# A fused attention kernel: fold, row terms and raw products in another order, tiny statistics products on ACT

## What was changed

Seven things change. Raw query products of the next image and its key/value transposes are issued interleaved (`MIX`) instead of one after the other. The pw query products wait for the taps of their own tile only. The row vectors (rstd times mean, rstd times row_v), t_b and row_c are made by ACT in tiny operations instead of the DVE, and their products use an A bank. x1 transposes, the vector products and the fold come ahead of the last two output weights, and the next image's denominators ahead of T instead of behind it. The eight row terms are spread over the units of T (`ROWS_AT`). `CARRY` (taps left for the image's own start) goes from 18 to 16, rstd sits behind 17 instead of 15 adds on GpSimd, and the lists of taps and products are set anew. The amount of convolution work is the same.

```diff
-CARRY = 18
+CARRY = 16
...
-TAPS_SCORES_PW, TAPS_DEN_PW, TAPS_SCORES_RAW, TAPS_DEN_RAW = 10, 4, 1, 0
-TAPS_Q_PW = (2, 3)
-TAPS_PROJ = (0, 1, 0, 0, 0, 0, 1, 2)
+TAPS_SCORES_PW, TAPS_DEN_PW, TAPS_SCORES_RAW, TAPS_DEN_RAW = 8, 3, 1, 0
+TAPS_Q_PW = (1, 4)
+TAPS_PROJ = (0, 1, 0, 0, 1, 0, 1, 2)
+TAPS_STAT = 3
 TAPS_HT = (0, 2, 0, 2)
-TAPS_FOLD = (1, 0)
-TAPS_T = (0, 2, 0, 1)
-TAPS_Q_RAW = (0, 1)
-TAPS_MAX = (2, 2, 2, 2, 2, 2, 0, 1, 0, 0)
-TAPS_ATT = (0, 0, 4, 4, 2, 2, 3, 5, 2, 1)
-
-LATES_PWKV = (2, 1, 0, 1, 0, 1, 0, 0)
-LATES_RAWKV = (3, 0, 0, 1, 6, 4, 5, 1)
-PRODUCTS_RAWKV = (0, 0, 0, 1, 0, 1, 0, 0)
+TAPS_FOLD = (0, 1)
+TAPS_T = (0, 1, 0, 1)
+TAPS_Q_RAW = (0, 0)
+TAPS_MAX = (2, 3, 2, 1, 3, 2, 3, 3, 2, 6)
+TAPS_ATT = (0, 0, 3, 4, 0, 2, 2, 4, 3, 2)
+
+LATES_PWKV = (2, 1, 0, 0, 1, 2, 0, 0)
+LATES_RAWKV = (2, 0, 2, 4, 8, 5, 9, 6)
+PRODUCTS_RAWKV = (0, 0, 0, 1, 0, 1, 0, 1)
 PRODUCTS_PWQ = 2
-PRODUCTS_RAWQ = (0, 0, 1, 1)
-PRODUCTS_KVT = (0, 0, 1, 0, 0, 1, 1, 1, 2)
-PRODUCTS_MB = 3
-PRODUCTS_X1 = (2, 1, 2, 0)
-PRODUCTS_X1T = (0, 2, 1, 0)
-PRODUCTS_FOLD = 1
-PRODUCTS_T = (1, 2, 0, 3)
-PRODUCTS_EXP = (2, 3, 4, 1, 1, 2, 1, 0, 0, 1)
-PRODUCTS_ATT = (1, 2, 2, 1, 1, 4, 3, 5, 0, 3)
-
-RSTD_AT = (15, 15)
-
-FIRST_TAPS = 65
+PRODUCTS_RAWQ = (0, 0, 0, 1)
+PRODUCTS_KVT = (0, 1, 0, 0, 0, 1, 1, 1, 1)
+PRODUCTS_MB = 5
+PRODUCTS_X1 = (3, 0, 2, 2)
+PRODUCTS_X1T = (0, 1, 0, 0)
+PRODUCTS_FOLD = 5
+PRODUCTS_T = (0, 2, 0, 3)
+ROWS_AT = (3, 3, 2, 0)
+PRODUCTS_EXP = (3, 2, 3, 1, 0, 3, 3, 6, 10, 2)
+PRODUCTS_ATT = (0, 3, 2, 1, 1, 6, 3, 8, 1, 5)
+
+RSTD_AT = (17, 17)
+
+FIRST_TAPS = 64
 
...
+A_TB = 2
+MIX = "qkkqkkqkkqkkk"
+DEN_AT = 3
...
+            if nx:
+                a_end = lay_out_mixed(b_ + 1, a_end)
...
-            a_end = lay_out(A_AT, [("x1t", A_X1T)], b_, a_end)
+            a_end = lay_out(A_AT, [("x1t", A_X1T), ("tb", A_TB), ("row", 1)], b_, a_end)
+            assert A_AT["row", b_] % A_BANKS >= T_PAIR
...
-            d_end = lay_out(D_AT, [("proj", D_PROJ), ("ht", D_HT), ("fold", 1), ("row", 1), ("t", D_T)], b_, d_end)
-            d_end = lay_out(D_AT, [("den_raw", nx), ("bc_raw", D_BC * nx)], b_ + 1, d_end)
+            d_end = lay_out(D_AT, [("proj", D_PROJ), ("ht", D_HT // 2), ("fold", 1), ("ht2", D_HT // 2)], b_, d_end)
+            d_end = lay_out(D_AT, [("den_raw", nx)], b_ + 1, d_end)
+            d_end = lay_out(D_AT, [("t", D_T)], b_, d_end)
+            d_end = lay_out(D_AT, [("bc_raw", D_BC * nx)], b_ + 1, d_end)
...
-                    if i == 0:
-                        pe.wait_ge(conv_dve, dve_count(b, DVE_TAPS))
+                    if h == 0:
+                        pe.wait_ge(conv_dve, dve_count(b, DVE_SEQ.index((t, NTAPS - 1)) + 1 if t not in SPLIT_TILES
+                                                       else DVE_TAPS))
...
-                if with_next:
-                    raw_qkv(b + 1, A_AT["raw_q", b + 1], Q_TILES)
-                denominators(D_AT["den_pw", b], D_AT["sc_pw", b], qp, A_AT["pwq", b] + A_PWQ)
-                if with_next:
-                    kv_transposes(b + 1)
+                units = MIX if with_next else ""
+                for n in range(max(len(units), DEN_AT + 1)):
+                    if n == DEN_AT:
+                        denominators(D_AT["den_pw", b], D_AT["sc_pw", b], qp, A_AT["pwq", b] + A_PWQ)
+                    if units[n:n + 1] == "q":
+                        raw_unit(b + 1, A_AT["st_pw", b] + 1 + n, Q_TILES, units[:n].count("q"))
+                    elif units[n:n + 1] == "k":
+                        kv_transposes(b + 1, units[:n].count("k"))
...
-                output_weights(b, 2)
-                output_weights(b, 3)
 
                 pe.wait_ge(x1_hi, D_PROJ * (b + 1))
                 for u in range(A_X1T):
@@ -633,38 +663,47 @@
                             mm = pe.transpose(dst[:, i * C + k * P:i * C + (k + 1) * P], x1[:, k, n:n + P], ident)
                     mm.then_inc(a_full, 1)
 
+                dst = a_slot(A_AT["tb", b])
+                pe.wait_ge(stat_products, b + 1)
+                for c in range(CK):
+                    for k in range(CK):
+                        mm = pe.matmul(dst[:, c:c + 1], fg[:, k, c * P:(c + 1) * P], rstd_mean[:, k:k + 1],
+                                       start=(k == 0), stop=(k == CK - 1))
+                for k in range(CK):
+                    mm = pe.matmul(dst[:, CK:CK + 1], rstd_mean[:, k:k + 1].to_broadcast([P, P]), row_v[:, k:k + 1],
+                                   start=(k == 0), stop=(k == CK - 1))
+                mm.then_inc(a_full, A_TB)
+
                 dst = d_slot(D_AT["fold", b])
+                pe.wait_ge(rstd_ready, CK * (b + 1))
                 for c in range(CK):
-                    pe.wait_ge(rstd_ready, CK * b + c + 1)
                     for k in range(CK):
                         mm = pe.matmul(dst[:, k * C + c * P:k * C + (c + 1) * P],
                                        stat_rstd[:, c:c + 1].to_broadcast([P, P]), ident, start=True, stop=True)
                 mm.then_inc(d_full, 1)
-                dst = d_slot(D_AT["row", b])
-                pe.wait_ge(stat_products, b + 1)
-                for c in range(CK):
-                    for k in range(CK):
-                        mm = pe.matmul(dst[:, NB + c:NB + c + 1], fg[:, k, c * P:(c + 1) * P], rstd_mean[:, k:k + 1],
-                                       start=(k == 0), stop=(k == CK - 1))
-                for k in range(CK):
-                    mm = pe.matmul(dst[:, NB + CK:NB + CK + 1], rstd_mean_v[:, k:k + 1].to_broadcast([P, P]), ones,
-                                   start=(k == 0), stop=(k == CK - 1))
-                for i in range(NB):
-                    for k in range(CK):
-                        mm = pe.matmul(dst[:, i:i + 1], x1[:, k, i * P:(i + 1) * P], rstd_v[:, k:k + 1],
-                                       start=(k == 0), stop=(k == CK - 1))
-                mm.then_inc(d_full, 1)
+                output_weights(b, 2)
+                output_weights(b, 3)
+                if with_next:
+                    denominators(D_AT["den_raw", b + 1], D_AT["sc_raw", b + 1], q_raw[:, (b + 1) % 2],
+                                 A_RQ[b + 1][-1] + 1)
+
+                terms = a_slot(A_AT["row", b])
+                blocks = 0
                 pe.wait_ge(d_free, D_AT["fold", b] + 1)
                 for u, (c, h) in enumerate(UNITS):
                     cols, m = slice(h * HALF, (h + 1) * HALF), slice(c * P, (c + 1) * P)
                     split_product(d_slot(D_AT["t", b] + u),
                                   [(fold_hi[:, k, m], fold_lo[:, k, m], hi[:, k, cols], lo[:, k, cols])
                                    for k in range(CK)]).then_inc(d_full, 1)
-                if with_next:
-                    denominators(D_AT["den_raw", b + 1], D_AT["sc_raw", b + 1], q_raw[:, (b + 1) % 2],
-                                 A_AT["raw_q", b + 1] + A_RAWQ)
-
-                pe.wait_ge(a_free, A_AT["x1t", b] + A_X1T)
+                    for i in range(blocks, blocks + ROWS_AT[u]):
+                        for k in range(CK):
+                            mm = pe.matmul(terms[:, i:i + 1], x1[:, k, i * P:(i + 1) * P], rstd_v[:, k:k + 1],
+                                           start=(k == 0), stop=(k == CK - 1))
+                        if i == NB - 1:
+                            mm.then_inc(a_full, 1)
+                    blocks += ROWS_AT[u]
+
+                pe.wait_ge(a_free, A_AT["row", b])
                 pe.wait_ge(d_free, D_AT["t", b] + CK)
                 energy(b, 0)
...
+                act.wait_ge(var_ready, CK * (b + 1))
+                act.wait_ge(rstd_ready, CK * (b + 1))
+                for c in range(CK):
+                    rstd = stat_rstd[:, c:c + 1]
+                    act.activation(rstd_v[:, c:c + 1], row_v[:, c:c + 1], ACT.Copy, scale=rstd)
+                    mm = act.activation(rstd_mean[:, c:c + 1], mv[:, c, 0:1], ACT.Copy, scale=rstd)
+                mm.then_inc(stat_products, 1)
+                act.wait_ge(a_full, A_AT["tb", b] + A_TB)
+                terms = a_bank(A_AT["tb", b])
+                for c in range(CK):
+                    act.activation(t_diff[:, c:c + 1], terms[:, c:c + 1], ACT.Identity, scale=-1.0, bias=u_b[:, c:c + 1])
+                act.activation(row_k, terms[:, CK:CK + 1], ACT.Identity, scale=-1.0, bias=row_c0).then_inc(a_free, A_TB)
+                act.wait_ge(a_free, A_AT["tb", b] + A_TB)
+                for c in range(CK):
+                    mm = act.activation(t_b[:, c:c + 1], t_diff[:, c:c + 1], ACT.Copy, scale=stat_rstd[:, c:c + 1])
+                mm.then_inc(t_bias_ready, 1)
                 act.wait_ge(fold_ready, b + 1)
                 act.activation(fold_hi[:], d_bank(D_AT["fold", b]).rearrange("p (k m) -> p k m", k=CK),
                                ACT.Copy).then_inc(fold_hi_ready, 1)
                 products(PRODUCTS_FOLD)
-                act.wait_ge(d_free, D_AT["row", b] + 1)
```

(128 more changed lines are left out.)

23 lines of the change are left out of this document (12 added, 11 removed).

## The program it belongs to

```python
h = moveaxis(x, 1, -1); q, k, v = h @ wq.T, h @ wk.T, h @ wv.T
qkv = moveaxis(concatenate([q, k, v], -1), -1, 1)
dw = conv(qkv, dw_kernel, 5x5, 'SAME', depthwise)
pw = conv(dw, pw_kernel, 1x1, groups=96)
f = concatenate([qkv, pw], 1).reshape(B, -1, 24, N)       # raw heads, pw heads
query, key_, value = relu(f[:, :, :8]), relu(f[:, :, 8:16]), f[:, :, 16:]
scores = einsum('bhdn,bhen->bhde', pad_ones(value), key_)
out = einsum('bhde,bhen->bhdn', scores, query)
out = out[:, :, :-1] / (out[:, :, -1:] + 1e-15)
x1 = conv(out, proj_kernel, 1x1) * inv + shift + x
...
norm = (x1 - mean) / sqrt(var + 1e-5)                     # over the image, per channel
F, G = f_w @ norm + f_b, g_w @ norm + g_b
attention = softmax(F.T @ G, -1)
H = h_w @ x1 + h_b
return o_w @ (H @ attention.T) + o_b + x1
```

## The kernel as it stood

| | before |
|---|---|
| median of 3 runs | 764.02 us (763.96 to 765.4) |
| profiled execution | 763.93 us, span 762.1 us |
| PE busy | 676.1 us (89%) |
| PEld busy | 501.4 us (66%) |
| DVE busy | 571.2 us (75%) |
| ACT busy | 457.2 us (60%) |
| POOL busy | 531.4 us (70%) |
| mean granted clock | 0.953 |
| the chain that ended last | PE 53%, DVE 20%, ACT 12%, POOL 9%, issue 3% |

### Its profile

One profiled execution on the slowest core, in us unless ns is written; L12 is line 12 of the kernel. 1 busy time (PEld: TensorE's weight loads), 2 busy tenths in 40 slices (PEclk: granted clock), 3 DMA queues, 4 the chain that ended last, 5 costly groups with the idle time before them and its releaser, 6 DMA issues.

```text
span 762.1 us, 8782 instructions
## 1 busy us (share of the span) xinstructions
PE 676.1 (89%) x3276; PEld 501.4 (66%) x3276; DVE 571.2 (75%) x694; ACT 457.2 (60%) x695; POOL 531.4 (70%) x248
## 2 busy tenths in 40 slices
PE   4999979988989999988988999898898975988998
PEld 3944448764857788655767887557577862376787
DVE  6999458996889979978699879978799884342221
ACT  4763447795468569784767777974676772122331
POOL 3469696796898999797789998796989974000000
PEclk9999977999999999999899999999899998797999
DMA  7000000001100000001100000000100000000000
GB/s 273 1 0 1 0 22 34 1 1 44 68 1 11 17 15 15 1 0 56 56 0 15 15 29 0 1 1 1 55 1 15 28 15 0 1 1 0 1 28 28
DMA packets 4938, 16.25 MB, mean 21 GB/s; under 512 B 800, under 2 KB 928, under 8 KB 3872
## 3 DMA queue, kind: packets, MB, share of 16 engines
q1 hardware_dynamic: 4896, 15.69, 5.5%
HBM read 11.50 MB, written 4.19 MB: 21 GB/s over the span
## 4 chain that ended last, share of the span: by engine, by line
PE 53%; DVE 20%; ACT 12%; POOL 9%; issue 3%; DMA 1%; POOLq 0%; SPq 0%; DVEq 0%; ACTq 0%
DVE ps L975 10%; PE ps L555 10%; POOL rows L1185 9%; PE ps L533 8%; PE ps L467 7%; PE ps L615 5%; ACT prod L788 4%; PE ps L566 3%; DVE small L1116 3%; PE ps L654 2%; PE ps L546 2%; PE ps L476 2%; PE ps L423 2%; PE ps L517 2%; PE ps L424 2%
## 5 line engine op out<-in xcount | busy, mean ns | idle before, releaser
L1185 POOL TENSOR_TENSOR conv<-conv,prod 128x930 f32<-128x930 f32 (+4 forms) x192 | 422.2, 2233 | 56.1 <-ACT prod L788 52.2
L975 DVE SCALAR_TENSOR_TENSOR ps<-raw,dw_sb,ps 128x960 f32<-128x960 f32 (+4 forms) x290 | 348.3, 1201 | 7.7
L788 ACT ACTIVATE prod<-raw,dw_sb 128x930 f32<-128x930 f32 (+4 forms) x228 | 245.8, 1139 | 10.5 <-POOL conv L1185 10.5
L555 PE MATMUL ps<-ht,pt 128*128 128x256 f32 x512 | 115.7, 380 | 1.6 <-ACT pt L909 1.6
L555 PEld LDWEIGHTS ps<-ht,pt 128*128 128x128 f32 x512 | 94.9, 190 | 14.0 <-ACT pt L909 2.4
L1185 POOL TENSOR_TENSOR rows<-rows,prod 128x930 f32<-128x930 f32 (+4 forms) x36 | 83.7, 2325 | 15.0 <-ACT prod L788 10.4
L900 ACT ACTIVATE rows<-ps,small 128x1024 f32<-128x1024 f32 x32 | 35.6, 1114 | 90.0 <-DVE small L1120 89.8
L533 PE MATMUL ps<-hi,t_hi 128*128 128x512 f32 x128 | 44.8, 431 | 17.8 <-ACT rows L900 17.8
L1116 DVE TENSOR_REDUCE small<-ps 128x1 f32<-128x1024 f32 x32 | 39.0, 1220 | 27.3 <-PE ps L533 27.3
L423 PE MATMUL ps<-hi,wqkv_hi 128*128 128x512 f32 x96 | 39.1, 407 | 10.4 <-DVE lo L325 10.2
L803 ACT ACTIVATE kt<-ps 128x256 f32<-128x256 f32 x68 | 31.9, 470 | 26.8 <-PE ps L578 23.4
(11 more groups left out here) (135 smaller groups left out, 1113.7 us busy)
## 6 DMA issues: line engine op xcount, KB each, us to landing
q_raw<-x_dram SPq DMA_DIRECT2D x4, 1024.0 KB, 5.7
x<-x_dram SPq DMA_DIRECT2D x4, 1024.0 KB, 4.8
out_dram<-x_t SPq DMA_DIRECT2D x16, 256.0 KB, 2.3
conv<-wqkv_dram SPq DMA_DIRECT2D x1, 768.0 KB, 4.5
conv<-fg_dram SPq DMA_DIRECT2D x1, 512.0 KB, 5.7
proj_sb<-proj_dram SPq DMA_DIRECT2D x1, 512.0 KB, 7.4
pw_sb<-pw_dram SPq DMA_DIRECT2D x1, 384.0 KB, 6.7
mask_sb<-masks_dram SPq DMA_DIRECT2D x1, 264.0 KB, 6.2
```

The source lines that it names most:

```text
L555: mm = pe.matmul(dst[:, 0:C], pt[:, i % PT_BUFS, j, :], ht[:, j, :], start=(j == 0), stop=(j == NB - 1))
L788: act.activation(dst, view, ACT.Copy, scale=weight(t, i)).then_inc(prod_ready, 1)
L975: return dve.scalar_tensor_tensor(dst, view, w, before, ALU.mult, ALU.add)
L1185: pool.tensor_tensor(total, total, product, ALU.add).then_inc(conv_pool, 1)
```

## On the chip

Change in run time: -2.6%.

The changed kernel takes 744.89 us (median of 4 runs, 743.25 to 747.27), the kernel before 764.71 us beside it (763.96 to 767.28): a ratio of 0.9737, 95% interval 0.970 to 0.9775. The gain is 20 us; 5 were forecast, and the time lies outside the range (751.5 to 767.5 us).

The account below looks back on a forecast made before the run. TensorE, busy nine tenths of the time, was taken to set the end by its work plus places where it runs dry or at a lower clock. Sum: 764 - 4 - 8 + 7 = 759 us, range 751.5 to 767.5.

Parts of the forecast that it names:

- shift of slack: Moved CARRY, later rstd and redistributed products shift slack among engines that are not the last: near zero, with noise.
- the way to a slower kernel: Ahead of T: more ACT products before x1_t and t_hi start fold and T 3 us later per image; 769 us, slower 0.22.
- Interleaving queries and key/value transposes: Key/value transposes among raw query products: ACT starts earlier, saving 1 to 1.5 us per image, three times: 4 us.
- The stage of T: Denominators ahead of T and spread row products save 1.5 us per image plus perhaps 0.7 of clock: 8; new wait returns 7.
- a new wait: Before the fold: TensorE stands 1.5 to 2 us per image for row vectors made by ACT: 7 us back.
- ACT's chain: After the x1 transposes: four x1_t copies at 0.54 us, one product of 1.13, four tiny operations of some 0.2: 4 us.
- Spreading the row products over T: Between T's units: with the denominators moved ahead, fills TensorE's gaps, about 1.5 us per image together.

## Afterwards

### Why the prediction was wrong

**The main cause was left out of the sum.** The prediction took the new lists of taps and products as a shift of slack "among engines that are not the last here: near zero". That step failed. Measured, 14.0 of the 20.6 us of span come from the softmax stage (from 69.4, 67.8, 66.9 us to 63.4 in each of the three images with a next one), whose order is unchanged. There the DVE was not spare: each row's maximum stands in its queue behind convolution taps of 1.2 us each. With four taps ahead of it one maximum started 2.6 us after its energy was ready and the next 3.1 us; the exponentials were late by as much, and TensorE, with one pair of banks for energies, stood 0.97 and 1.56 us. With three taps in the first place and five instead of six before each maximum it stood 0 and 0.78. TensorE waits 6.4 us of the stage in image 1 before and 2.9 us after. With the DVE's softmax taps alone put back into the changed kernel both waits returned, the stage took 66.3 us and the kernel 0.9885 of the time before, against 0.9737; with ACT's softmax products alone put back the stage took 64.2 us. So some two thirds of that stage's gain depend on the place of the taps and a fifth on that of the products; the rest is not assigned, and some 1.5 of the 14.0 us are a lower clock in one image of the kernel before.

**GpSimd's additions had to leave the stage too.** In the kernel before they ended 1.2 us before TensorE needed them. With only the new softmax taps put into the kernel before, the stage got 1.1, 1.1 and 0.1 us shorter instead of the 6.0, 4.4 and 3.5 of the whole change, and in image 1 TensorE then waited 1.07 us for the last addition; the kernel took 0.9954 of the time before. In the changed kernel more additions are done ahead of the stage, and they end 4.8 us early. The prediction put this too at nothing.

**The lists pay only with the new order of stages.** With all new lists in the old order the softmax stage was 63.5 us in two images and 64.9 in one, but the kernel took 0.9976 of the time before: from projection to first energy it took 47.8 us instead of 43 to 44.4. It also started its first image some 7 us later. The lists put more work right ahead of T (five products of ACT before t_hi instead of one, three more taps before the fold), and the old order had nothing for TensorE to do in that time: it stood 2.17 us for the fold. In the new order the last output weights and the denominators stand there and the stretch takes 43.8 us. The prediction saw these five products, as the way to a slower kernel (769 us, though 3 us per image on top of its 759 would be 771): in the new order they were hidden; in the old order they were not.

**Interleaving queries and key/value transposes** was right in its mechanism and sized too small: 4 us forecast, 6.6 us measured over three images (24.6 to 22.4 us each). In image 1 TensorE's idle time fell from 3.6 to 2.0 us, near the 1 to 1.5 us forecast, and its busy time by 0.7, which was not in the term. Undoing it alone brought the stretch back to 24.4 to 25.8 us and the kernel to 0.9854.

**The stage of T** came out as forecast only in its sum, and that is luck: -1 us forecast and +0.3 measured over four images, but in image 1, where both parts were read, each was more than twice as large as forecast, and they cancelled. Per image 2.2 us were to be saved by filling gaps and by the clock, and 1.5 to 2 lost to a new wait. In image 1, row products, T and denominators took 15.3 us before (365.44 to 380.74) and 10.2 after (361.01 to 371.25), so 5.1 were saved. Only 1.5 of these are idle time (there is none after); the other 3.6 are busy time, with the granted clock at 0.78 before and 1.00, the 2.4 GHz level, after. The clock was the larger part, and 0.7 was put for it.

Against it, the x1 transposes and what follows them up to that point took 8.3 us more, of which 3.7 are output weights that moved there, so 4.5 were lost. TensorE's new wait for the vectors that ACT makes was 2.70 us. ACT's chain was as forecast, 3.8 us long against 4, but it starts 0.70 us after the first transpose (349.55 against 348.85), and this offset was left out; the rows of the kernel before have it too (0.69). Behind the wait came a cost that was not in the sum: the next sixteen output-weight products ran at 0.66, partly at the 1.2 GHz level, and took 5.31 us instead of 3.69. Before that stretch TensorE had stood for those 2.70 us and then done twelve products of one column and eight of 128. The tiny operations of ACT themselves were near the 0.2 us that was assumed: they start 0.18 to 0.20 us apart (352.45, 352.65, 352.83, 353.02 us). The Trainium skill, page "VectorE: DVE Perf Modes", section "The TRN2 errata", gives ScalarE 224 cycles plus the elements at 1.2 GHz for operations within SBUF, which is 0.19 us for one element; the spacing in this trace agrees, while its recorded durations (0.30 to 0.32 us) are longer.

**Spreading the row products over T** was right in its sign and mostly wrong in its mechanism. With the row products in one block behind the first unit of T the kernel took 0.981 of the time before instead of 0.9737, but TensorE's idle time ahead of the softmax stage hardly changed. Hidden gaps are worth 0.4 to 0.5 us per image; in two images T took 12.4 instead of 9.2 us without any gap, at a granted clock of 0.72 instead of 1.00.

What stays open: the kernels with one part put back lost more in total than their stage shows, by up to some 7 us for ACT's products, and their traces show longer stretches where no list acts. These are stretches of lower clock: in that kernel the last one took 68.6 instead of 65.5 us for the same products, at 0.95 instead of 1.00. Why the clock falls in one of these kernels and not in another isn't shown. The stage lengths, read at a granted clock of 1.00, are the firmer evidence, and the shares above rest on them. The new order with all old lists was not tried, nor GpSimd's additions moved alone.

### What to carry to other kernels

Filler work on an engine that also holds one short link of a loop (here the row maximum) is not slack: count how late that link starts behind what it waits for, row by row, before calling a new distribution neutral. An engine 87% busy in a stage (58.84 of 67.83 us) can set its length through the order of its queue. Then look for the limit right behind: here GpSimd's additions, 1.2 us away, left no more than 1.1 us of the 4.4 when the taps alone were moved. When filler is moved out of one stage, look at what TensorE has to do where it lands; the same lists gave nothing in one order of stages and 2.6% together with the other. Read the granted clock of each stretch beside its length before giving the difference to the edit.

### What the runs showed of the hardware

A DVE operation on two elements per partition can take as long as a GpSimd addition. In the kernel before with all new lists, rstd times row_v (two SBUF inputs) took 2.17 to 2.18 us in three of four images, where in the kernel before it takes 0.16 in all four:

```profile
367.50 2.18 DVE L1078 TENSOR_TENSOR small<-small 128x2 f32<-128x2 f32 x1
...
367.40 2.25 POOL L1185 TENSOR_TENSOR conv<-conv,prod 128x960 f32<-128x960 f32 x1
```

It starts 0.10 us after a GpSimd addition and ends 0.03 us after it (369.68 against 369.65). In the kernel before, the product of t_b with rstd took 0.88 us in image 1 and up to 1.26 us, where 0.16 is its least. The Trainium skill, page "SBUF — State Buffer", section "Who interferes with whom", says that a DVE tensor_tensor with both inputs in SBUF contends with GpSimd's reads, and that the pair of ports which the two engines share is an exclusive lock. These rows agree: the DVE's operation ended only when the addition had. ACT's tiny products, which took their place in the change, stay between 0.28 and 0.33 us in every image. That is a steadier price on a path that TensorE waits for, but the change of engine was not tried by itself, and its share of the gain is not known.

The granted clock also fell behind a block of narrow products while TensorE was never idle. Right behind 32 products of one column in one block, T ran partly at the 1.2 GHz level in all four images of the kernel before (0.81, 0.69, 0.70 and 0.67), and in two of four images of the changed kernel with the block put back (0.72). Spread as 12, 12 and 8 between the units of T, they left it at 1.00 in all four images of the changed kernel, with T's length at 9.22 to 9.31 us.
